# Running maxima in the first feed-forward block, one rounding pass moved to VectorE, and a projection moved behind the first rows of the scan

**Profile.** How to read it: one execution, slowest core, us unless ns; L and a number is a source line. 1 busy time by engine, 2 the same in 40 slices (tenths; PEclk the granted TensorE clock), 3 DMA queues, 4 the chain that set the end, 5 groups by cost and what they waited for, 6 DMA issues and landing times.

```text
span 2441.4 us, 26347 instructions
## 1 busy us (share of the span) xinstructions
PE 2060.5 (84%) x9096; PEld 1153.2 (47%) x9096; DVE 1997.9 (82%) x2422; ACT 1507.8 (62%) x2395; POOL 1144.2 (47%) x562
## 2 busy tenths in 40 slices
PE   4998878898899887889789988888978988888886
PEld 2236664345424665434542466543543256644444
DVE  7865879996985678998797577899788748799977
ACT  3664478774376547876547645787464655577844
POOL 2111249992322116997222122799532302389942
PEclk8999999999999998999999999899999999989998
DMA  6200000000220000000031000000003100000000
GB/s 215 89 1 1 18 1 1 1 1 1 86 63 1 1 18 1 0 1 1 1 109 40 1 1 18 0 1 0 1 14 109 27 1 1 1 0 1 1 1 18
DMA packets 41074, 51.29 MB, mean 21 GB/s; under 512 B 9072, under 2 KB 32368, under 8 KB 40944
## 3 DMA queue, kind: packets, MB, share of 16 engines
q1 hardware_dynamic: 40944, 49.62, 6.3%
HBM read 26.25 MB, written 10.49 MB: 15 GB/s over the span
## 4 chain that ended last, share of the span: by engine, by line
DVE 40%; PE 35%; ACT 11%; issue 8%; POOL 4%; DMA 1%; SPq 0%; DVEq 0%; ACTq 0%; POOLq 0%
DVE big L2208 17%; PE psum L835 10%; ACT big L1317 5%; PE psum L983 5%; ACT mid L1317 5%; PE psum L971 3%; PE psum L956 3%; PE psum L1175 3%; DVE mid L1809 2%; PE psum L990 2%; PE psum L1208 2%; POOL big L2359 2%; DVE negmax L1908 2%; PE psum L900 2%; DVE mid L2099 1%
## 5 line engine op out<-in xcount | busy, mean ns | idle before, releaser
L1317 ACT ACTIVATE big<-psum 128x512 f32<-128x512 f32 (+2 forms) x604 | 457.0, 775 | 275.5 <-PE psum L971 146.0
L2359 POOL TENSOR_TENSOR big<-big 128x2048 f32<-128x2048 f32 x124 | 561.8, 4531 | 39.4 <-DVE big L2208 38.9
L1175 PE MATMUL psum<-big,ident 128*128 128x512 f32 x992 | 506.2, 616 | 65.6 <-POOL big L2359 65.6
L2208 DVE TENSOR_TENSOR_SCAN big<-psum,b,big 128x512 f32<-128x512 f32 x404 | 489.6, 1263 | 8.3 <-ACT psum L1317 8.2
L1908 DVE TENSOR_REDUCE negmax<-psum 128x1 f32<-128x512 f32 x512 | 318.6, 678 | 35.2 <-PE psum L956 34.1
L1317 ACT ACTIVATE psum<-mid,aneg 128x512 f32<-128x512 f32 x404 | 268.5, 680 | 81.0 <-DVE big L2208 80.9
L1175 PEld LDWEIGHTS psum<-big,ident 128*128 128x128 f32 x992 | 173.9, 193 | 230.9 <-POOL big L2359 141.9
L956 PE MATMUL psum<-mid 96*128 96x512 bf16 x512 | 187.1, 385 | 26.5 <-DVE negmax L1908 12.8
L971 PE MATMUL psum<-mid 98*128 98x512 bf16 x512 | 182.0, 382 | 15.8 <-ACT big L1317 12.1
L1317 ACT ACTIVATE mid<-mid 128x513 f32<-128x513 f32 (+3 forms) x120 | 105.8, 886 | 116.9 <-DVE mid L1778 115.4
L2141 DVE TENSOR_TENSOR big<-mid,psum 128x1024 f32<-128x1024 f32 (+1 forms) x128 | 157.3, 1229 | 15.5 <-PE psum L1146 15.5
(11 more groups left out here) (235 smaller groups left out, 3896.3 us busy)
## 6 DMA issues: line engine op xcount, KB each, us to landing
mid<-big SPq DMA_DIRECT2D x192, 64.0 KB, 2.6
mid<-scratch SPq DMA_DIRECT2D x192, 64.0 KB, 2.2
scratch<-big SPq DMA_DIRECT2D x4, 1536.0 KB, 6.3
out<-hres SPq DMA_DIRECT2D x8, 513.0 KB, 3.8
onorm<-in_x SPq DMA_DIRECT2D x8, 512.0 KB, 4.3
big<-in_w SPq DMA_DIRECT2D x2, 1024.0 KB, 6.3
big<-in_wg SPq DMA_DIRECT2D x1, 1024.0 KB, 9.6
big<-in_wu SPq DMA_DIRECT2D x1, 1024.0 KB, 11.6
```

The lines of the kernel that those rows point to most:

```text
L1175: mm = nc.tensor.matmul(y_psum[:, c], ident[:, :], st(1, k)[:, c], start=(n == 0), stop=(n == NS - 1))
L1317: return nc.scalar.activation(o, a, func, **kw)
L2208: V.tensor_tensor_scan(st(0, k)[:, c], decays(DT * k + c), bx, b0[:, p, n, c:c + 1], ALU.mult, ALU.add).then_inc(scanned, 1)
L2359: G.tensor_tensor(st(1, k), st(0, k), c_row(k).unsqueeze(1).broadcast_to([P, DT, S]), ALU.mult).then_inc(hc_ready, 1)
```

**Old kernel.**

| | before |
|---|---|
| median of 3 runs | 2438.21 us (2436.58 to 2440.09) |
| the profiled execution's own time | 2443.21 us |
| its span | 2441.4 us |
| TensorE (PE) busy | 2060.5 us, 84% |
| VectorE (DVE) busy | 1997.9 us, 82% |
| ScalarE (ACT) busy | 1507.8 us, 62% |
| GpSimd (POOL) busy | 1144.2 us, 47% |
| granted TensorE clock, mean | 0.957 |
| chain that ended last | DVE 40%, PE 35%, ACT 11%, issue 8%, POOL 4% |

**Computes.**

```python
h = _L0_tok_ref(x, ...)                                   # 16-head softmax attention
h = jnp.concatenate([cls_tok broadcast, h], axis=1)
h = h + _L0_attn_ref(_layernorm(h), ...)                  # diagonal recurrence
h = h + _L0_ffn_ref(_layernorm(h), ...)
h = h + _L1_attn_ref(_layernorm(h), ...)                  # conv, softplus step, scan over 16 states, gate by silu(z)
h = h + _L1_ffn_ref(_layernorm(h), ...)                   # gate/up/down, quantised

def act_quant(x):
    scale = 127.0 / jnp.clip(jnp.max(jnp.abs(x), axis=-1, keepdims=True), 1e-05)
    return jnp.clip(jnp.round(x * scale), -128, 127) / scale

# _L0_ffn_ref: 256 -> 1024 -> 256
h = bit_linear(x, w1)                                     # act_quant(x) @ weight_quant(w1).T
h = depthwise_conv1d(h, conv_w, conv_b)                   # 3 taps along the tokens
h = jax.nn.silu(h)
return bit_linear(h, w2)                                  # needs max |h| of each token over all 1024 channels
```

**Patch.** There are four parts. In the loop of the first block ScalarE writes the absolute value of each tile after its silu, and VectorE takes a running maximum per tile, in place of the two reductions of four tiles per batch; the loop on both engines is longer by these steps. Batch 1's tiles 5 to 7 are rounded by VectorE in one pass, after GpSimd has scaled them, in place of ScalarE's two. `down_project` takes batch 1's tiles in the order 0 to 4, then 5 to 7 in the first block. At the scan's start B's first row is spread before the last z product, C's first and B's second row come before `project_first`, which now writes to another bank and whose copy by ScalarE stands two steps later.

```diff
@@ -591,7 +591,8 @@
         prod = signal("prod")
         prod_abs = signal("prod_abs")
         prod_max = signal("prod_max")
-        half_max = signal("half_max")
+        f_abs = signal("f_abs")
+        f_max = signal("f_max")
         taps_ready = signal("taps_ready")
 
         raw_n = KT * HID
@@ -881,7 +882,7 @@
                         if q == 3:
                             pe.wait_ge(prod_max, (HT - 1) * (p + 1))
                         else:
-                            pe.wait_ge(absmax_part, q_of(q, p))
+                            pe.wait_ge(*((f_max, (HT - 1) * (p + 1)) if q == 1 else (absmax_part, q_of(q // 2, p))))
                         slot_free(f"T{q}", p)
                         for c, (t0, n) in enumerate(CHUNKS):
                             mm = nc.tensor.transpose(chunk(f"T{q}", p, c)[0:n, :], mid1(p, 6)[:, t0:t0 + n], ident[:, :])
@@ -908,7 +909,7 @@
                         for c in range(KT):
                             slot_free(f"{name}{c}", p)
                         parts_of = [range(DVE_TILES), range(DVE_TILES, HT)]
-                        for n, tiles in enumerate(parts_of[::-1] if p else parts_of):
+                        for n, tiles in enumerate(parts_of[::-1] if f and p else parts_of):
                             if tiles[0]:
                                 pe.wait_ge(q_ready, q_of(2 * f + 1, p))
                             else:
@@ -1135,11 +1136,6 @@
                         mm = nc.tensor.matmul(flat_slot("first", 0)[:, o:o + NS], bcp[:, p, 1 + q * P:1 + (q + 1) * P],
                                               sel[:, 0:NS], start=True, stop=True)
                 mm.then_inc(full[FILLS["first", 0][0]], 1)
-                for name, p in IN_ORDER:
-                    inputs(name, p)
-
-
-                pe.wait_ge(bc_split, 6 * PAIR)
 
                 def spread_row(k, r, o):
 
@@ -1154,11 +1150,17 @@
                         pe.wait_ge(z_silu, LAST_Z)
                     spread_row(k, k % NS, b_psum).then_inc(b_spread, 1)
 
+                for name, p in IN_ORDER:
+                    if (name, p) == IN_ORDER[-1]:
+                        spread_b(0)
+                    inputs(name, p)
+
+
                 def spread_c(k):
                     if k:
                         pe.wait_ge(c_copied, k)
                     else:
-                        pe.wait_ge(w_first, 1)
+                        pe.wait_ge(z_silu, DT * PAIR)
                     if k and by_pe(k - 1):
 
                         pe.wait_ge(scanned, DT * k)
@@ -1172,6 +1174,8 @@
                         pe.wait_ge(hc_ready, k + 1)
                     if n == 0 and k:
                         pe.wait_ge(gated, c + 1)
+                    elif k == 0 and c == DT - 1:
+                        pe.wait_ge(w_first, 1)
                     mm = nc.tensor.matmul(y_psum[:, c], ident[:, :], st(1, k)[:, c], start=(n == 0), stop=(n == NS - 1))
                     if c == DT - 1:
                         mm.then_inc(y_summed, 1)
@@ -1195,11 +1199,10 @@
 
                 def project_first():
 
-                    pe.wait_ge(z_silu, DT * PAIR)
                     pe.wait_ge(first_state, PAIR + 6)
                     for c in range(KT):
                         for k in range(DT):
-                            mm = nc.tensor.matmul(c_psum[:, PAIR * c:PAIR * c + PAIR], wout[:, k, c * P:(c + 1) * P],
+                            mm = nc.tensor.matmul(y_psum[:, DT - 1, PAIR * c:PAIR * c + PAIR], wout[:, k, c * P:(c + 1) * P],
                                                   y0[:, k, :], start=(k == 0), stop=(k == DT - 1))
                     mm.then_inc(w_first_full, 1)
 
@@ -1209,10 +1212,9 @@
                                               start=(k == 0), stop=(k == DT - 1))
                     return mm
 
-                spread_b(0)
+                spread_c(0)
+                spread_b(1)
                 project_first()
-                spread_b(1)
-                spread_c(0)
                 for k in range(PAIR * NS):
                     if k + 2 < PAIR * NS:
                         spread_b(k + 2)
@@ -1349,7 +1351,7 @@
                     o, y = mid_bf(p, 5, HT)[:, DVE_TILES:], big8(p, 0)[:, DVE_TILES:]
                     act.wait_ge(pool_scaled, PAIR * (q // 2) + p + 1)
                     run(y, y, ACT.Identity, bias=round_bias[:, 0:1]).then_inc(q_lifted, 1)
-                    act.wait_ge(q_lifted, PAIR * (q // 2) + p + 1)
+                    act.wait_ge(q_lifted, q // 2 + p + 1)
                     run(o, y, ACT.Identity, bias=round_bias[:, 1:2]).then_inc(q_ready, 1)
 
                 def squares(q, p):
@@ -1479,7 +1481,7 @@
                 inverse_root(2, 0)
                 copy_rows(0, (0,))
                 squares(2, 1)
-                for s in range(PAIR * HT + 5):
+                for s in range(PAIR * HT + 6):
                     if s == AT_R2:
                         log_variance(2, 1)
                         inverse_root(2, 1)
@@ -1502,9 +1504,17 @@
                     elif 0 <= p < PAIR:
                         act.wait_ge(f_tap2, tile_count(PE_CONV, p, c))
                         run(big8(p, 1)[:, c], big8(p, 1)[:, c], ACT.Silu).then_inc(f_silu, 1)
-                for p in range(PAIR):
-                    copy_rows(1, (p,))
-                    round_last(1, p)
+                    p, c = divmod(s - 6, HT)
+                    if 0 <= p < PAIR:
+
+                        act.wait_ge(f_silu, HT * p + c + 1)
+                        if c >= 3:
+                            act.wait_ge(f_max, (HT - 1) * p + c - 2)
+                        run(mid1(p, 4 + c % 2) if c else mid1(p, 6), big8(p, 1)[:, c], ACT.Abs).then_inc(f_abs, 1)
+
+                copy_rows(1, (0,))
+                round_last(1, 0)
+                copy_rows(1, (1,))
                 load_ln_exp()
                 for p in range(PAIR):
                     squares(3, p)
@@ -1620,14 +1630,15 @@
                             if c == 1:
                                 if k == 0:
                                     copy_b(0)
-                                    act.wait_ge(w_first_full, 1)
-                                    run(wy0[:, :], c_psum[:, 0:PAIR * KT], ACT.Copy).then_inc(w_first, 1)
                                 if k >= 2:
                                     act.wait_ge(hc_ready, k - 1)
                                 act.wait_ge(c_spread, k + 1)
                                 run(c_row(k), c_psum, ACT.Copy).then_inc(c_copied, 1)
                             if c == (1 if k else 2) and k + 1 < PAIR * NS:
                                 copy_b(k + 1)
+                            if k == 0 and c == DT - 1:
+                                act.wait_ge(w_first_full, 1)
+                                run(wy0[:, :], y_psum[:, DT - 1, 0:PAIR * KT], ACT.Copy).then_inc(w_first, 1)
                             if c == 2 and n == 1:
                                 act.wait_ge(dtx_full, p + 1)
                                 run(dtx_t(p), c_parts, ACT.Copy).then_inc(dtx_turned, 1)
@@ -1804,20 +1815,12 @@
                     V.tensor_reduce(mid1(p, 6), a.rearrange("p c t -> p t c"), AX_X, ALU.max,
                                     apply_absolute_value=True).then_inc(absmax_part, 1)
 
-                def half_max_of(p, n):
-
-                    V.tensor_reduce(mid1(p, (6, 7)[n]), big8(p, 1)[:, 4 * n:4 * n + 4].rearrange("p c t -> p t c"), AX_X,
-                                    ALU.max, apply_absolute_value=True).then_inc(half_max, 1)
-                    if n:
-                        dve.wait_ge(half_max, 2 * p + 2)
-                        V.tensor_tensor(mid1(p, 6), mid1(p, 6), mid1(p, 7), ALU.max).then_inc(absmax_part, 1)
-
-                def running_max(p, c):
-
-                    dve.wait_ge(prod_abs, HT * p + c + 1)
+                def running_max(p, c, absolute, done):
+
+                    dve.wait_ge(absolute, HT * p + c + 1)
                     if c > 1:
-                        dve.wait_ge(prod_max, (HT - 1) * p + c - 1)
-                    V.tensor_tensor(mid1(p, 6), mid1(p, 6), mid1(p, 4 + c % 2), ALU.max).then_inc(prod_max, 1)
+                        dve.wait_ge(done, (HT - 1) * p + c - 1)
+                    V.tensor_tensor(mid1(p, 6), mid1(p, 6), mid1(p, 4 + c % 2), ALU.max).then_inc(done, 1)
 
                 def scales(q, p):
 
@@ -2022,7 +2025,7 @@
                 add_recurrence(1)
                 quantise(0, 0, mid2(0, 0), mid2(0, 2), mid_bf(0, 1, 2))
                 centre(2, 1)
-                for s in range(PAIR * HT + 4):
+                for s in range(PAIR * HT + 7):
                     if s == AT_N2:
                         norm_maxima(2, 1)
                     if s == AT_T0:
@@ -2048,22 +2051,19 @@
                         V.scalar_tensor_tensor(out=acc[:, 0:T - 1], in0=hd[:, 1:T], scalar=col("cw", 3 * c + 2),
                                                          in1=acc[:, 0:T - 1], op0=ALU.mult, op1=ALU.add).then_inc(
```

(19 more changed lines are left out.)

**Estimate beforehand.** VectorE was taken as the bound where the first block ends, busy 21.81 of 22 us. Gains of 1 + 3.5 + 2.5 = 7 us per turn, 28 us in four turns, gave 2411 us, range 2399 to 2427.

**After the run.** About level: a run takes 0.48% less time than it did.

The changed kernel takes 2428.37 us (median of 5 runs, 2421.95 to 2428.8) against 2440.06 us (2436.58 to 2442.23) of the kernel before, run beside it. The ratio is 0.9952, with a 95% interval of 0.9937 to 0.9966: faster by 0.5%, where 1.1% was forecast, and 1.4 us above the forecast range.

What follows compares the result with a forecast made beforehand.

Steps and rivals of the forecast that it cites:

- the running maxima: First block's loop: fourteen maxima and sixteen absolute values replace four reductions per turn; 1 us per turn booked as won.
- the scan's start: Scan's start: moving 3.54 us of projection behind B's second and C's first rows brings GpSimd's product about 2.5 us forward.
- the rounding: Batch 1, first block: one VectorE pass, TensorE starting on five ready tiles; saves 1.5 + 3.7 less 1.5, about 3.5 us.
- The loop: First block's loop: about 20 to 22 us on both engines in the 22 us, ending some 3 to 5 us later.
- What lies behind the loop: After the loop: most of the 7.34 us of batch 1's two reductions goes; only 1 us booked, the scales' chain staying serial.
- paces the scan: Scan: GpSimd's product paces it, so bringing that product forward by about 2.5 us counts as gain per turn.

**Why the prediction was half right.**

The forecast was 2411 us: 7 us won in each of four turns, 28 in all. The kernel takes 2428.4, 11.7 us less than before. The direction was right. Of three terms, one (the running maxima, 1 us won per turn) had the wrong sign, one (the scan's start, 2.5 us) was too large, and one (the rounding, 3.5 us) came out near its size, in part by luck. The main cause of the miss is that the reductions which the running maxima replace had covered a pass of GpSimd: without them VectorE's scaling of batch 0's tiles and GpSimd's shut each other out, and the scaling takes 5.75 us in place of 2.83.

Distances below are counted in each turn from the second recurrence scan, the last long pass ahead of the first feed-forward block, to the rounding of batch 0; from there to the centring of batch 1 for the third block; and from there to GpSimd's first scan product. "Clean" turns are those in which the loop was not lengthened by 1.1 to 1.7 us by a stretch at the lower TensorE clock.

**The rounding: right in size, partly by luck.** The prediction booked 3.5 us per turn for letting VectorE round batch 1's last three tiles in one pass and letting TensorE begin with the five tiles that are ready. From batch 0's rounding to batch 1's centring the traces show 21.3, 21.8, 19.6 and 21.4 us before and 17.2 after in every turn, 3.8 us on average. In the second turn TensorE's wait fell from 5.22 to 1.92 us. With the rounding alone taken back, the kernel took 2449.2 us, more than before the change. But the prediction took the 5.90 us of TensorE's 32 matmuls for their own cost. They were so long because the granted clock was at its lower level, after the wait of 5.22 us, for most of their length (0.61 on average); the same matmuls of batch 0 took 3.68 us in the kernel before, and those of batch 1 take 3.68 in the changed one. In the third turn of the kernel before they already took 3.67, and there the stretch won 2.4 us; in the other three it won 4.1 to 4.6. That the clock would come back was no part of the reasoning.

**The loop: right.** It was to end 3 to 5 us later on both engines, with ScalarE and VectorE nearly full. From the second recurrence to the first scales it takes 55.4 us before and 59.8 after in clean turns, 4.3 us more. In the 22 us from 844 to 866 of the second turn they were less full than forecast, 18.4 and 19.9 us in place of 20 to 22.

**What lies behind the loop: wrong, and the main cause of the miss.** The prediction took away most of the 7.34 us of the two last reductions, gave no price to what else would change in the passes behind them, and booked 1 us won per turn. In fact batch 0's rounding begins 72.2 us after the recurrence, not 69.3: 2.9 us lost per clean turn. With the running maxima alone taken back the kernel took 2420.3 us, 8 us less than the whole change. The step that failed is the price of what follows: the reductions were not mere cost, they covered GpSimd's scaling of batch 0's tiles 5 to 7. Beside the reductions GpSimd took 3.09 us and VectorE 3.7 for each of them, and neither was slowed. Without them GpSimd's pass meets VectorE's scaling, which reads two tensors from SBUF, and that went from 2.83 to 5.75 us, while GpSimd, which had begun 0.03 us earlier, kept its 3.09. So they do not share; VectorE waits: in the second turn GpSimd's pass ends at 874.38, and 2.83 us later, at 877.2, the scaling should end that began at 871.32; it ends at 877.07. The Trainium skill, page "SBUF — State Buffer", section "SBUF: two separate sides", states it as an exclusive lock on a port pair, held for the whole instruction by whichever of the two engines comes first; under "Who interferes with whom" it says that on trn2 a `tensor_reduce` never contends, while a `tensor_tensor` with both inputs in SBUF contends with GpSimd's reads. The trace agrees, with 3.09 us for GpSimd beside a reduction and 5.75 us for VectorE beside GpSimd. The row for it was there before the change: in batch 1, where VectorE's scaling began first, GpSimd needed 5.59 us for a pass that takes it 3.09 elsewhere.

**The clock, the second part of the same loss.** VectorE's program has batch 0's scales behind batch 1's last maxima, so TensorE, after the filling matmuls that the program gives it to keep it busy, idled 4.21 us. It then spread the rows at a granted clock of 0.50, the lower level, in 5.11 us and not 2.86. With 27 filling matmuls in place of 10 and nothing else changed the kernel took 2422.2 us, and the rounding began 1.6 us earlier. With GpSimd's pass cut to a sliver as well, which leaves most of three tiles unscaled, it took 2408.6 us and the rounding began at 68.0 us: 1.3 us ahead of the reductions. That is close to the 1 us that the prediction had booked: its sum held where GpSimd's pass and the lower clock are absent. Of the distance of 4.2 us between 72.2 and 68.0, the clock is 1.6 and GpSimd 2.6.

**Holding GpSimd back is no cure.** With the clock kept and GpSimd starting only when VectorE had scaled, the kernel took 2422.4 us, no better than with the clock alone: GpSimd's pass then held up a VectorE pass of 128x5 elements for 2.03 us instead of 0.17.

**The scan's start: right in direction, but too large.** 2.5 us per turn were booked for moving the 3.54 us of projection behind the first rows of B and C. The scan's first product on GpSimd comes 1.9, 1.6 and 1.9 us earlier in three turns and not at all in the first, 5.4 us in all; with this order alone taken back the kernel took 2434.9 us, and the same distance was 1.85 us longer in all four turns. The row of the kernel before had the size: VectorE waited 1.68 us ahead of its second product, and the prediction set 2.5 us against it without a row for the difference. The 1.9 us are these 1.68 and a wait of 0.42 us behind that product, less 0.2. In the first turn TensorE did the projection in 1.92 us, at the higher clock, and VectorE did not wait. The other half of the move, B's first row ahead of the last z product, won nothing, and for the reason that spoiled the maxima. It let VectorE begin its first product 1.7 us earlier, but the next pass, 128x8 elements with both inputs in SBUF, then met a GpSimd pass of 5.87 us and took 1.80 us in place of 0.17, ending 0.03 us behind GpSimd's. With the order taken back it took 0.17 in all four turns. Nor is it GpSimd alone that paces the scan, as the prediction had it: from 960 to 1080 us of the kernel before, VectorE is busy 119.2 of 120 us and GpSimd 112.7.

Over the four turns of the two traces the three distances make 15.3 us won (rounding), 10.6 lost (maxima) and 5.4 won (scan), 10.1 us in all. Against the prediction's 28 us the maxima fall short by 14.6 and the scan's start by 4.6, and the rounding exceeds its share by 1.3. The two executions differ by 14.4 us and the medians by 11.7; most of what the three distances leave over is in the attention, which the change leaves alone. What remains open is whether another order would give more, for instance batch 0's scales ahead of batch 1's last maxima, which would end TensorE's idleness at its root. That was not tried.

**What to carry to other kernels.**

Before a long pass is shortened or moved, look at what the other engines do beneath it. A reduction on VectorE may be slow, but GpSimd ran beside it at full pace here (3.09 us); a pass with two tensors from SBUF in its place made one of the two engines wait for the whole instruction of the other (5.75 us for 2.83). Price the passes that will newly overlap by a row in which they already do, and size the removal of a wait by the wait in the row, not by the length of what caused it (here 1.85 us gained for a wait of 1.68, behind 3.54 us of matmuls).

**What the runs showed of the hardware.**

VectorE and GpSimd excluded each other by the instruction, whichever began first: 5.75 us for a VectorE pass of 2.83, or 5.60 for a GpSimd pass of 3.09. It also struck the smallest passes: a `TENSOR_SCALAR` over 128x5 f32 elements took 2.03 us in place of 0.17, and a `TENSOR_TENSOR` over 128x8 took 1.80 in place of 0.17, each ending 0.03 us behind GpSimd's pass. But a rounding of 128x2565 elements from f32 to bf16 began at 884.19 in the changed kernel, while GpSimd's pass ran until 887.09, and took 2.83 us, as it does alone (878.59). So not every form of `TENSOR_SCALAR` waits for GpSimd.
